# Mask products of a graph-attention kernel as two of 64 columns each, and the order of small products around them

### What does this kernel compute?

```python
# layers 0, 1, 2 (slopes 0.2, 0.2, 0.01); layer 0 sums and scores entity_embs
e = leaky_relu((h @ a1)[:, None] + (h @ a2)[None, :])
e = where(adj > 0, e, -9e15)
x = layernorm(x + elu(softmax(e, axis=1) @ h))     # 8192 x 8192 scores per layer
# layer 3
x = layernorm(x + relu((adj.T @ x) @ U.T / deg[:, None]))
```

### Which lines change?

Each mask product of 128 weight columns becomes two of 64, one into partitions 0 to 63 and one into 64 to 127. `turn` uses all 128 rows of its weights, with `ident` or a `turn_w` that holds both halves side by side, in place of 64 rows at a time; two blocks of both halves come out of one turn, and the copies and additions behind it follow (`turned`, `turned_to`). On TensorE `mask` stands ahead of the fills of its step instead of behind them. Which steps go to ScalarE in layer 0 is swapped (even for odd), also for the conversion to bytes; two steps of the very last stage go to `relu`; ScalarE converts to bytes right behind `relu`; in layer 0 the pieces of `finish_rows` stand at other steps. Constants are built accordingly (one more is counted), and `h_sum` lies in `e_o`.

```diff
@@ -69,8 +69,8 @@
     def by_relu(k):
         L, s, u = k // KT, k % KT // TS, k % TS
         if L == LAYERS - 1 and s == NS - 1:
-            return False
-        return u % 2 == 1 if L == 0 else u % 8 not in (2, 5, 7)
+            return u < 2
+        return u % 2 == 0 if L == 0 else u % 8 not in (2, 5, 7)
 
     relus_to, maxes_to = [], []
     for k in range(LAYERS * KT):
@@ -79,7 +79,7 @@
 
 
     def by_vector(n):
-        return n >= EARLY0 and n % 2 == 1
+        return n >= EARLY0 and n % 2 == 0
 
     bytes_a, bytes_v = [], []
     for n in range(KT):
@@ -219,7 +219,7 @@
         sel_col = sb("sel_col", [P, 4], F32)
         sum_at = sb("sum_at", [P, PARTS], F32)
         ones = sb("ones", [P, P], F32)
-        turn_w = sb("turn_w", [P, 2, FA], F32)
+        turn_w = sb("turn_w", [P, 2, 2, FA], F32)
         lin_w = sb("lin_w", [P, FA], F32)
         wa_rows = sb("wa_rows", [P, LAYERS, 2, F], F32)
         s_col = sb("s_col", [P, 2, NB], F32)
...
@@ -281,6 +280,10 @@
         flat = banks[:, :, :].rearrange("p k n -> p (k n)")
         misc = banks[:, 7, :]
         misc_b = misc.bitcast(BF16)
+        turned = misc[:, 0:4 * FA].rearrange("p (b h f) -> p h b f", b=2, h=2)
+
+        def turned_to(i):
+            return acc_sb[:, :, :].rearrange("p (h b) f -> p h b f", h=2)[:, :, 2 * i:2 * i + 2, :]
 
         def z(k):
             i = k % 2 if k < KT else (k - KT) % 3
...
@@ -543,9 +545,7 @@
 
             def copy_turned(name, S, h):
                 act.wait_ge(fill_done, fill_no[(name, S, h)] + 1)
-                act.activation(acc_sb[:, SB // 2 * h:SB // 2 * h + SB // 2, :],
-                               misc[:, 0:SB // 2 * FA].rearrange("p (b f) -> p b f", b=SB // 2), ACT.Copy)\
-                   .then_inc(fill_copied, 1)
+                act.activation(turned_to(h), turned, ACT.Copy).then_inc(fill_copied, 1)
 
             def copy_acc(S, early=False):
                 act.wait_ge(pv_done, TS * S + SPLIT if early else TS * (S + 1))
@@ -639,6 +639,8 @@
                             copy_acc(S, True)
                         if k + LEAD < KT * LAYERS and by_relu(k + LEAD):
                             relu(k + LEAD)
+                        if L == 0 and k + EARLY0 < SB * CH and not by_vector(k + EARLY0):
+                            to_bytes(k + EARLY0)
                         if S > 0:
                             if u - 1 in TURN_AT and not two_part(S - 1):
                                 copy_turned("turn", S - 1, TURN_AT.index(u - 1))
@@ -666,9 +668,6 @@
                                 copy_r2(version(S + 1, True), r2_at.index(u - 1))
                         if two_part(S) and u - 1 == EARLY_TURN_AT[0]:
                             copy_turned("early turn", S, 0)
-                        if L == 0 and k + EARLY0 < SB * CH and not by_vector(k + EARLY0):
-                            to_bytes(k + EARLY0)
-
             S = NS * LAYERS
             copy_acc(S - 1)
             for h in range(2):
@@ -725,7 +724,9 @@
             dve.tensor_copy(wa_rows[:, :, :, :], misc[:, 0:6 * F].rearrange("p (l k f) -> p l k f", l=3, k=2))\
                .then_inc(wa_rows_done, 1)
             dve.wait_ge(fold_ps_done, 1)
-            dve.tensor_copy(turn_w[:, :, 0:F], misc[:, F:3 * F].rearrange("p (l f) -> p l f", l=2))
+            for h in range(2):
+                part = slice(F * h, F * h + F)
+                dve.tensor_copy(turn_w[part, :, h, 0:F], misc[part, F:3 * F].rearrange("p (l f) -> p l f", l=2))
             dve.tensor_copy(lin_w[:, 0:F], misc[:, 0:F]).then_inc(fold_done, 1)
 
             dve.wait_ge(wa_rows_done, 1)
...
@@ -907,7 +908,11 @@
                     if i == 11:
                         dve.tensor_reduce(t_col[:, (L + 1) % 2, blocks], o, AX_X, ALU.add).then_inc(st_done, 1)
 
-            FINISH_AT = (6, 7, 9, 12, 14, 15, 20, 23, 25, 26, 28, 30)
+            def finish_at(L):
+                if L == 0:
+                    return (6, 8, 10, 12, 14, 16, 18, 22, 24, 26, 28, 30)
+                return (6, 7, 9, 12, 14, 15, 20, 23, 25, 26, 28, 30)
+
 
             def rescale_sums(S):
                 dve.wait_ge(fill_copied, fill_no[("early turn", S, 1)] + 1)
@@ -915,10 +920,8 @@
                 then(dve.tensor_tensor(acc_sb[:, :, :], acc_sb[:, :, :], wide(e_small[:, 7, :], FA), ALU.mult))
 
             def add_turned(S, h):
-                part = acc_sb[:, SB // 2 * h:SB // 2 * h + SB // 2, :]
                 dve.wait_ge(fill_done, fill_no[("turn", S, h)] + 1)
-                dve.tensor_tensor(part, misc[:, 0:SB // 2 * FA].rearrange("p (b f) -> p b f", b=SB // 2), part, ALU.add)\
-                   .then_inc(fill_copied, 1)
+                dve.tensor_tensor(turned_to(h), turned, turned_to(h), ALU.add).then_inc(fill_copied, 1)
 
             def split(s, i):
                 blocks = slice(SB * s, SB * s + SB)
...
@@ -1150,14 +1153,14 @@
                 next_fill((name, S, h))
                 pe.wait_ge(acc_copied, version(S, name == "early turn") + 1)
                 L = S // NS
-                part = slice(F * h, F * h + F)
-                for b in range(SB // 2):
-                    into = misc[:, FA * b:FA * b + FA]
+                for i in range(2):
+                    b, into = 2 * h + i, misc[:, 2 * FA * i:2 * FA * i + 2 * FA]
                     if L == 0:
-                        pe.matmul(into[:, 0:F], acc_t[part, P * b:P * b + P], ident[part, part], start=True, stop=True)
-                        last = pe.matmul(into[:, F:FA], den_t[:, P * b:P * b + P], den_at[:, h:h + 1], start=True, stop=True)
+                        two = into.rearrange("p (h f) -> p h f", h=2)
+                        pe.matmul(two[:, :, 0:F], acc_t[:, P * b:P * b + P], ident[:, :], start=True, stop=True)
+                        last = pe.matmul(two[:, :, F], den_t[:, P * b:P * b + P], den_at[:, :], start=True, stop=True)
                     else:
-                        last = pe.matmul(into, acc_t[part, P * b:P * b + P], turn_w[part, L - 1, :], start=True, stop=True)
+                        last = pe.matmul(into, acc_t[:, P * b:P * b + P], turn_w[:, L - 1, :, :], start=True, stop=True)
                 last.then_inc(fill_done, 1)
 
             def mask(k):
@@ -1178,8 +1181,10 @@
                     else:
                         pe.wait_ge(chunk_in[slot_of[g]], 16 * fills_of[g])
                 for b in range(SB):
-                    last = pe.matmul(into[:, P * b:P * b + P], edges8(g)[:, b, P * (jb % SB):P * (jb % SB) + P],
-                                     big_diag[:, :], start=False, stop=False, skip_group_check=True)
+                    for i in range(2):
+                        at = P * (jb % SB) + F * i
+                        last = pe.matmul(into[F * i:F * i + F, P * b:P * b + P], edges8(g)[:, b, at:at + F],
+                                         big_diag[:, :], start=False, stop=False, skip_group_check=True)
                 last.then_inc(mask_done, 1)
 
             def add(k):
@@ -1224,6 +1229,10 @@
                             clear(range(4, 6))
                         fresh = u == 0 or two_part(S) and u == SPLIT
                         if not fresh:
+                            add(k)
+                        if k + LEAD < KT * LAYERS:
+                            mask(k + LEAD)
+                        if fresh:
                             add(k)
                         if S > 0 and u in TURN_AT:
                             turn("turn", S - 1, TURN_AT.index(u))
@@ -1257,11 +1266,6 @@
                                 r2_fill(version(S + 1, True), r2_at.index(u))
                         if two_part(S) and u in EARLY_TURN_AT:
                             turn("early turn", S, EARLY_TURN_AT.index(u))
-                        if k + LEAD < KT * LAYERS:
-                            mask(k + LEAD)
-                        if fresh:
-                            add(k)
-
             S = NS * LAYERS
             for h in range(2):
                 turn("turn", S - 1, h)
```

More of the change, by code:

```diff
@@ L242, in build @@
         t_top = sb("t_top", [P, 2 * LAYERS], F32)
-        h_sum = sb("h_sum", [P, F], F32)
         half = sb("half", [P, SB], F32)
@@ L370, in build @@
         LOADS_IN = 16 * (3 * LAYERS + 1)
-        CONSTS = 10
+        CONSTS = 11
         @block.sync
@@ L435, in _ @@
                 pool.memset(fold[:, F * side:F * side + F], 0.0).then_inc(fold_step, 1)
-            pool.memset(turn_w[:, :, F:FA], 0.0).then_inc(fold_step, 1)
+            pool.memset(turn_w[:, :, :, :], 0.0).then_inc(fold_step, 1)
             pool.memset(lin_w[:, F:FA], 0.0).then_inc(fold_step, 1)
@@ L444, in _ @@
                                base=-(F - 1), pattern=[[0, 1]], channel_multiplier=1).then_inc(consts_done, 1)
[L445 to L450, removed]
+            for h in range(2):
+                pool.affine_select(out=turn_w[:, :, h, F:FA], in_=turn_w[:, :, h, F:FA], compare_op=ALU.not_equal, fill=1.0,
```

(9 more changed lines are left out.)

### What did one profiled run look like?

One profiled execution on the slowest core, in us unless ns is written; L12 is line 12 of the kernel. 1 busy time (PEld: TensorE's weight loads), 2 busy tenths in 40 slices (PEclk: granted clock), 3 DMA queues, 4 the chain that ended last, 5 costly groups with the idle time before them and its releaser, 6 DMA issues.

```text
span 3698.1 us, 62965 instructions
## 1 busy us (share of the span) xinstructions
PE 3456.0 (93%) x24650; PEld 1477.5 (40%) x24650; DVE 3243.3 (88%) x5052; ACT 3186.3 (86%) x3223; POOL 188.7 (5%) x158
## 2 busy tenths in 40 slices
PE   3299999999999999999999999999999999999997
PEld 3133333333333333344434443333344434444776
DVE  4898988989898698999999997998999899978887
ACT  5698988889898887899999999998999999986765
POOL 0000000000000000000000000100000000000332
PEclk9599999999999999999999999999999999999998
DMA  9887878778787511111122111111211122123663
GB/s 313 308 300 245 285 240 278 259 249 287 248 282 247 182 58 58 58 69 69 69 78 72 69 69 69 69 59 59 78 69 69 69 80 69 69 74 111 249 228 102
DMA packets 124137, 547.29 MB, mean 148 GB/s; under 512 B 21440, under 2 KB 25536, under 8 KB 91072
## 3 DMA queue, kind: packets, MB, share of 16 engines
q1 hardware_dynamic: 121776, 541.18, 42.3%
q10 hardware_dynamic: 2064, 2.10, 0.3%
HBM read 474.02 MB, written 69.21 MB: 147 GB/s over the span
## 4 chain that ended last, share of the span: by engine, by line
PE 61%; DVE 15%; issue 11%; ACT 9%; DMA 3%; SPq 1%; POOL 0%; DVEq 0%; ACTq 0%; POOLq 0%
PE banks L1194 27%; PE banks L1181 15%; DVE scrap L780 7%; PE banks L1295 6%; PE banks L1171 5%; ACT prob L609 4%; PE banks L1202 4%; DMA ring<-in_adj 3%; DVE banks L856 3%; ACT banks L598 2%; ACT ring L512 1%; DVE ring L939 1%; ACT rows L517 1%; PE banks L1160 1%; PE banks L1157 1%
## 5 line engine op out<-in xcount | busy, mean ns | idle before, releaser
L780 DVE CUSTOM_DVE_ANT_0 scrap<-ring,t_row 128x1024 int8<-128x1024 int8 x1536 | 1816.9, 1220 | 43.7 <-ACT ring L512 31.0
L1194 PE MATMUL banks<-prob,h_mem 128*64 128x512 f32 x6144 | 1679.0, 626 | 17.9 <-ACT prob L609 13.3
L856 DVE SCALAR_TENSOR_TENSOR banks<-rows,nb_col 128x1024 f32<-128x1024 f32 x680 | 876.4, 1291 | 290.3 <-ACT prob L609 210.1
L609 ACT ACTIVATE prob<-banks,at_col 128x1024 f32<-128x1024 f32 x856 | 952.4, 1113 | 192.2 <-PE banks L1181 178.7
L1181 PE MATMUL banks<-big_diag,ring 128*128 128x128 bf16 x12288 | 963.7, 222 | 61.1 <-DVE banks L856 60.1
L1181 PEld LDWEIGHTS banks<-big_diag,ring 128*128 128x128 fp8e4 x12288 | 699.1, 98 | 752.0 <-issue 450.8
L598 ACT ACTIVATE banks<-rows,tb_col 128x1024 f32<-128x1024 f32 x856 | 955.6, 1116 | 8.4
L609 ACT ACTIVATE prob<-banks,t_col 128x1024 f32<-128x1024 f32 x680 | 751.3, 1105 | 52.5 <-PE banks L1181 52.1
L1194 PEld LDWEIGHTS banks<-prob,h_mem 128*64 128x64 f32 x6144 | 308.7, 136 | 205.8 <-ACT prob L609 45.2
L512 ACT ACTIVATE ring<-ring 128x1024 int8<-128x1024 int32 x292 | 306.0, 1048 | 72.8 <-DMA ring<-in_adj 72.5
L1171 PE MATMUL banks<-rows_sb,sel 3*128 3x512 bf16 x1712 | 348.5, 388 | 0.0
(11 more groups left out here) (169 smaller groups left out, 1072.4 us busy)
## 6 DMA issues: line engine op xcount, KB each, us to landing
ring<-in_adj SPq DMA_DIRECT2D x512, 512.0 KB, 4.5
ring<-mask_bytes SPq DMA_DIRECT2D x192, 1024.0 KB, 4.8
mask_bytes<-ring SPq DMA_DIRECT2D x64, 1024.0 KB, 6.5
out_x<-x_cur SPq DMA_DIRECT2D x8, 256.0 KB, 3.8
prob<-in_L_gnn_a SPq DMA_DIRECT2D x6, 0.2 KB, 7.8
prob<-in_L_gnn_W SPq DMA_DIRECT2D x3, 16.0 KB, 7.7
x_cur<-in_x ACTq DMA_DIRECT2D x1, 0.2 KB, 13.4
prob<-in_L_gnn_U SPq DMA_DIRECT2D x1, 16.0 KB, 7.1
```

Source lines behind the costliest of these rows:

```text
L609: act.activation(prob[:, k % PROBS, :], z(k), ACT.Exp, bias=shift[:, lp, jb:jb + 1]).then_inc(exp_done, 1)
L780: dve.tensor_tensor_reduce(scrap[:, no % 2, :], chunk(g)[:, b, :], t_row[:, W * c:W * c + W], 1.0, -3.0e38, ALU.add, ALU.max, part_max[:, ...
L856: dve.scalar_tensor_tensor(out=z(k), in0=rows[:, S % 2, 0, :], scalar=nb_col[:, lp, jb:jb + 1], in1=rows[:, v % 2, 1, :], op0=ALU.max, op1 ...
L1194: last = pe.matmul(banks[F * h:F * h + F, 6, :], x_aug[:, jb, :], prob[:, k % PROBS, BANK * h:BANK * h + BANK], start=fresh, stop=False, s ...
```

### How fast was the old version?

| what | before |
| --- | --- |
| median of the launches (two, 3682.36 and 3692.09) | 3687.23 us |
| the profiled execution's own time | 3699.99 us |
| its span | 3698.1 us |
| TensorE busy (matmuls) | 3456.0 us, 93% |
| VectorE busy | 3243.3 us, 88% |
| ScalarE busy | 3186.3 us, 86% |
| DMA engines, share in q1 | 42.3% |
| mask products (L1181): count, mean of one | 12288, 222 ns |
| weighted sums (L1194): count of records, mean of one | 6144, 626 ns |
| row products of three rows (L1171) | 1712, 388 ns |
| column sums of layer 0 (L1202) | 2048, 605 ns |

### What happened to the run time?

New time over old: 0.9717, so faster.

The kernel after takes 3584.11 us (median of 3583.43 and 3584.80), before 3687.23 us: the ratio is 0.9717, with a 95% interval of 0.9677 to 0.9757. Its profiled execution spans 3582.9 us.

The account below looks back on a forecast made before the run. TensorE was taken to bound the kernel, with ScalarE close behind. Gains of 31 us in layer 0, perhaps 55 of 102 later and a few from turns and fills made about 90 us: 3600 us, range 3490 to 3740.

Parts of the forecast that it names:

- About 0.1 us is lost at each switch between whole-array masks and half-array sums, and halves take that away: TensorE, mask to sums and sums to mask: masks on halves save 0.1 us per iteration in layer 0, 0.14 in layers 1, 2.
- A pair of 64-column products costs 62 ns instead of 57: Mask bursts on TensorE: sixteen products and weight loads replace eight, adding 0.04 us per iteration.
- TensorE gains 31 us in layer 0 and 102 us later, of which ScalarE lets 55 through: Net on TensorE: 512 x 0.06 us in layer 0, 1024 x 0.10 later, where ScalarE is 5% from its limit.
- The turns and the fills moved behind masks give a few us more: Turns and row fills: a few us gained, since ScalarE gets its scores earlier.
- The strongest way to the other side, halves that do not overlap: Mask bursts: a pair takes 114 ns, burst grows 0.46 us, kernel about 4180 us; slower by over 2% had chance 0.20.

### Why the time came out as it did, and where the prediction was wrong

The kernel went from 3687.23 to 3584.11 us, by 103 us. The main cause is that TensorE changes its tiling less often in every step, because the mask products now use halves of the array as the weighted sums behind them do: splitting the mask products alone brought 72 us (3616.29). The second cause is the turns, with half as many products that no longer change between 64 and 128 rows: the new turns alone brought 59 us (3628.76). Both together and nothing else brought 124 us (3566.40). These three gains are against the launches of the kernel before made beside each run. The rest of the change took about 18 us of that back.

The prediction was 3600 us with a range of 3490 to 3740 and faster by over 2% as the likeliest case; time and direction are as forecast. Its steps fared differently:

- *About 0.1 us is lost at each switch between whole-array masks and half-array sums, and halves take that away.* Right. From the last mask product to the sums 149 ns became 53; from the sums to a mask with no row product between 525 became 423. With one mask product of eight whole again, and no more work, the kernel took 3739.79 us. The Trainium skill, page TensorEngine Tiling (Array Packing), section Key Properties, says that changing the tiling mode drains the engine; the trace agrees in so far as each change costs about 0.1 us for these products. Where the sums follow a split mask directly, their own start to last start also shrank, from 487 to 435 ns, which was not foreseen.
- *A pair of 64-column products costs 62 ns instead of 57.* Right within 2 ns: from the first to the last start of a burst, eight whole products took 401 ns, 57 ns apart, and the eight pairs take 417, 60 ns apart. A load of 64 columns takes 110 ns and one of 128 columns took 98, yet sixteen fit beside the products. The same page, section Restrictions and Gotchas, says that column tiling excludes fast weight load; the longer load of half the columns is in line with that, though no run tests it.
- *TensorE gains 31 us in layer 0 and 102 us later, of which ScalarE lets 55 through.* The split alone gave 42 us in layer 0 and 42 in layers 1 and 2 between the profiled launches, and that is 12 us more than between the medians (72). So the later layers gave less than forecast. In layer 0 the time at 1.2 GHz also fell, from 82 to 34 us, and part of the 42 us is that. That ScalarE holds back the later layers was right: its busy time, 477 of 500 us, is now above TensorE's 468, and the loads for the sums wait 104 us for it where it was 34.
- *The turns and the fills moved behind masks give a few us more.* This is the step that failed. The new turns alone were worth 59 us, and the moved fills had the other sign. In layer 0 a turn was eight small products that changed between 64 and 128 rows each time; it took 2.7 us at full clock and now takes 1.0, about 28 us in 16 turns. A turn of the later layers went from 1.10 to 0.71 us, 14 us in 36 turns. Third comes the granted clock: in the profiled launch before it was 1.2 GHz behind 13 of the 14 turns within layer 0, in sum for 82 us, in which the same mask burst took 1.03 us for 0.62; with the new turns alone there is none of that left. What the clock costs can be estimated from the 22 launches of the kernel before. They run from 3679.68 us at a mean granted clock of 0.976 to 3699.99 us at 0.968, 2.1 us for each 0.001. The new turns alone raised the mean clock from 0.973 to 0.980, some 14 us. The three terms add up to 56 of the 59 us. With the old turns put back into the new kernel it took 3656.84 us, 73 more; the clock fell from 0.978 to 0.968, 21 us by the same estimate, and with the 42 us of the turns themselves that is 63 of the 73.
- *The strongest way to the other side, halves that do not overlap.* It did not come: busy time of the mask products rose by 1% with twice their number.

So the good total was in part luck. The turns were undervalued by over 50 us; a split worth 72 us instead of 86, the cost of the new order and the overlap of the two gains offset that in part. What failed was looking at the steady steps alone, which have no turn in them; the half-clock stretches could be seen in the granted clock, 0.96 from 300 to 900 us in layer 0 against 1.00 in layer 1.

Why the rest of the change costs time can be said for layers 1 and 2. With the split masks and the new turns but all else as before, these layers are 19.6 us shorter than in the kernel after, and layer 0 is as long (1199.0 and 1200.5 us). In layers 1 and 2 nothing else differs but masks that stand ahead of the fills, and two steps at the very end. Of the 19.6 us, 14.4 lie in the 106 steps that have both a fill and a product of three rows: the two used to start together, and a mask now stands between them, which makes two switches more (1.96 against 2.21 us for such a step). So the order costs, at least in these steps, by the same mechanism by which the split gains.

Open stays what the order, the swap of ScalarE's and VectorE's steps, and the moved conversions and pieces do singly in layer 0. With the swap alone undone the kernel took 3599.71 us, so there it helps. Open too is how much of a turn's gain is fewer products and how much fewer changes between 64 and 128 rows: no run changed one of them alone. And the clock's share is an estimate from launches that differ by chance, not from a run that changed it.

### What carries over to other kernels?

Count the changes of tiling on TensorE and give neighbouring products one tiling, even where a product gets narrower and there are twice as many: a switch costs about 0.1 us between the bursts here. Let small products that need no switch between them follow each other, and do not put a burst of another tiling in between. Look at rare events with their after-effects: turns filled 3% of layer 0 (41 of 1275 us), but with the turns of the later layers and the clock behind them their repair was worth nearly as much as one in every step. And undo a bundle part by part, since one part of this one cost time.

### What did the runs show of the hardware that was not expected?

- Eight small float32 products on changing rows, 2.7 to 3.0 us in sum, were followed by 3.4 to 6.8 us at 1.2 GHz behind 13 of 14 turns of layer 0, though TensorE showed no pause. With split masks and the same turns it was 7 of 14 (34 us). In no kernel with the new turns, 1.0 us long, did such a stretch begin directly behind one. The same level still came back there, for 10 us in layer 0 of the kernel after and 20 with whole masks beside the new turns, in stretches that began 4 to 6 us ahead of a turn. So the old turn is neither the only occasion nor always one.
- Sixteen weight loads of 110 ns and sixteen products started within 417 ns: one load and one product every 28 ns, on two halves of the array.
- From the first to the last start of the four records of the float32 sums lay 487 ns behind whole-array masks. Behind split ones it was 435 to 438 ns where the sums started less than 0.08 us behind the last mask product's start, and 487 where they came later.
